# Experts and state-space stage of a decoder in one block, and half of the attention mask moved from TensorE to VectorE

**Profiler page.** How to read it: one execution, slowest core, us unless ns; L and a number is a source line. 1 busy time by engine, 2 the same in 40 slices (tenths; PEclk the granted TensorE clock), 3 DMA queues, 4 the chain that set the end, 5 groups by cost and what they waited for, 6 DMA issues and landing times. The chain is left out here.

```text
span 1976.6 us, 32958 instructions
## 1 busy us (share of the span) xinstructions
PE 1681.8 (85%) x10810; PEld 1030.6 (52%) x10810; DVE 1460.3 (74%) x2143; ACT 1144.0 (58%) x1973; POOL 1012.0 (51%) x870
## 2 busy tenths in 40 slices
PE   6999999999467777777598888988875999899997
PEld 5877787787235555643133333433332666644443
DVE  3666666566598987356199999999995999666665
ACT  3555555555378887647465566656641677444444
POOL 1222232223257776636276777677763666423433
PEclk9999999999668877779699999999997999899999
DMA  4000000000000000000021221022101000000000
GB/s 149 12 12 16 16 11 16 11 11 12 15 4 13 9 8 12 12 11 33 37 93 53 86 91 69 27 86 91 70 27 48 27 30 25 17 1 11 11 5 16
DMA packets 30951, 64.32 MB, mean 33 GB/s; under 512 B 5319, under 2 KB 18068, under 8 KB 26644
## 3 DMA queue, kind: packets, MB, share of 16 engines
q1 hardware_dynamic: 30868, 63.26, 8.8%
HBM read 48.30 MB, written 2.36 MB: 26 GB/s over the span
## 5 line engine op out<-in xcount | busy, mean ns | idle before, releaser
L1785 POOL TENSOR_TENSOR m_state<-m_state,m_c_wide 128x512 f32<-128x512 f32 x256 | 335.5, 1336 | 135.3 <-DVE m_state L2052 135.3
L241 POOL TENSOR_TENSOR probs<-probs,row_inv 128x512 f32<-128x512 f32 x128 | 133.7, 1045 | 344.3 <-DVE row_inv L449 344.3
L2052 DVE TENSOR_TENSOR_SCAN m_state<-m_decay,psum 128x1024 f32<-128x1024 f32 x128 | 292.5, 2285 | 10.8
L1867 PE MATMUL psum<-m_state,w_ident 128*128 128x512 f32 x512 | 255.9, 621 | 9.8 <-POOL m_state L1785 9.1
L1980 ACT ACTIVATE m_decay<-m_delta,m_minus_a 128x508 f32<-128x508 f32 x256 | 166.8, 710 | 114.6 <-DVE m_state L2052 77.8
L677 POOL TENSOR_TENSOR s_probs<-s_probs,s_row_inv 128x1232 f32<-128x1232 f32 x64 | 143.9, 2248 | 106.1 <-DVE s_row_inv L1034 105.9
L796 PE MATMUL psum<-w_ident,s_probs 128*77 128x128 f32 x1024 | 172.1, 312 | 23.8 <-POOL s_probs L677 13.6
L929 ACT ACTIVATE s_probsT<-psum 77x512 f32<-77x512 f32 x256 | 143.7, 589 | 58.4 <-PE psum L796 57.4
L796 PEld LDWEIGHTS psum<-w_ident,s_probs 128*77 128x77 f32 x1024 | 131.1, 168 | 77.2 <-issue 34.4
L438 DVE TENSOR_REDUCE row_max<-psum 128x4 f32<-128x512 f32 x128 | 87.7, 685 | 107.0 <-PE psum L287 106.8
L382 ACT ACTIVATE probs<-probs 128x512 f32<-128x512 f32 x128 | 81.1, 634 | 144.8 <-DVE probs L440 144.8
(11 more groups left out here) (267 smaller groups left out, 3890.8 us busy)
## 6 DMA issues: line engine op xcount, KB each, us to landing
m_c_wide<-m_c_scratch SPq DMA_DIRECT2D x32, 1024.0 KB, 6.3
x_all<-ys SPq DMA_DIRECT2D x40, 256.0 KB, 2.3
ctxTs<-in_ctxT SPq DMA_DIRECT2D x16, 154.0 KB, 2.2
xTs<-in_xT SPq DMA_DIRECT2D x8, 256.0 KB, 2.7
xs<-in_x SPq DMA_DIRECT2D x8, 256.0 KB, 2.7
s_xT<-xT_all SPq DMA_DIRECT2D x8, 256.0 KB, 2.5
out<-ys SPq DMA_DIRECT2D x8, 256.0 KB, 2.3
w_f_w<-in_f_w SPq DMA_DIRECT2D x3, 512.0 KB
```

The source lines that it names most:

```text
L241: pool.tensor_tensor(probs[:, q % 4, :, :], probs[:, q % 4, :, :], row_inv[:, q % 4, :].unsqueeze(2).broadcast_to([P, 4, P]), ALU.mult).th ...
L1785: pool.tensor_tensor(state[:, k % R, i, :], state[:, k % R, i, :], c_wide[:, k // 2 * 2 + i, :], ALU.mult)\
L1867: last = pe.matmul(sum_bank[k % 2][:, :], c.w["ident"][:, :], state[:, k % R, i, :], start=False, stop=(k // 2 == NS // 2 - 1 and i == 1))
L2052: dve.tensor_tensor_scan(state[:, k % R, :, :].rearrange("p i c -> p (i c)"), decay[:, k % RD, :, :].rearrange("p i c -> p (i c)"), drive_ ...
```

**Timings so far.**

| what | value |
|---|---|
| median of runs | 1983.91 us |
| profiled execution, its own time | 1978.41 us |
| its span | 1976.6 us |
| TensorE busy over the span | 1681.8 us (85%) |
| VectorE busy | 1460.3 us (74%) |
| ScalarE busy | 1144.0 us (58%) |
| GpSimd busy | 1012.0 us (51%) |
| from 50 to 480 us (attention): TensorE / VectorE / ScalarE busy, of 430 us | 426.84 / 275.86 / 246.99 us |
| from 950 to 1000 us: granted clock of TensorE | 0.69 |
| last norm of the experts on ScalarE (L1264) | 940.48 to 942.13 us |
| last copy of the experts to `xT_all` (L132) | 943.39 to 943.99 us |

**Reference program.**

```python
x = layernorm(x + causal_attention(x))         # 16 heads of 64
x = layernorm(x + cross_attention(x, ctx))     # 16 heads of 8, 77 context rows
x = layernorm(x + linear_experts(x))           # 8 experts, top 2
x = layernorm(x + mamba(x))                    # inner width 256, 16 states
x = layernorm(x + cross_attention(ctx, x))
x = layernorm(x + gated_experts(x))
```

```python
# causal attention
scores = einsum('bhsq,bhtq->bhst', q, k)
weights = softmax(where(causal, -inf, scores) / sqrt(64))
# linear experts
probs = softmax(x @ router_w.T); topk_vals, topk_idx = top_k(probs, 2)
topk_w = topk_vals / (topk_vals.sum(-1) + 1e-6)
out = ((x @ W[topk_idx] + probs[topk_idx]) * topk_w).sum(over the two)
# mamba: xc, z = split(x @ in_proj.T); u = silu(conv(xc) + bias)
# dt, B, C = split(u @ x_proj.T); delta = softplus(dt @ dt_proj.T + bias)
# h = exp(delta * A) * h + delta * B * u;  y = (h . C + u * D) * silu(z);  out = y @ out_proj.T
```

**Modification.** In attention, TensorE lays the mask under the even heads alone, and VectorE adds it to the bank of the odd heads in place, ahead of their row maximum. The stage of the experts and the state-space stage become one block: the set-up of the second comes at the head of the block; the experts' large buffers are taken from buffers of the second (`y`, `state`, `gate`, `du`) that it fills later; TensorE and ScalarE run the first steps of group 0's front between and ahead of the experts' last tails. In group 0 the product that used `late_bank` uses bank 0. The table preload at the head of the state-space stage is gone.

```diff
 causal_attention, TensorE
-                for half in range(2):
-                    mask = pe.matmul(score_bank[half][:, :], c.ident16[:, :], c.causal16[:, :], start=True, stop=False)
+                mask = pe.matmul(score_bank[0][:, :], c.ident16[:, :], c.causal16[:, :], start=True, stop=False)
...
                         last = pe.matmul(score_bank[half][:, m * P:(m + 1) * P], qT[rows, r, hp, :], kT[rows, r, hp, :],
-                                         start=False, stop=(m == 3))
+                                         start=(half == 1), stop=(half == 1 or m == 3))
 causal_attention, VectorE
                 src = score_bank[half][:, :].rearrange("p (m t) -> p m t", m=4)
+                if half == 1:
+                    dve.tensor_tensor(src, src, c.w["causal"][:, :].unsqueeze(1).broadcast_to([P, 4, P]), ALU.add)
+                    dve.drain()
                 dve.tensor_reduce(row_max[:, half, :], src, X, ALU.max)
 linear_experts, TensorE
                     if j == 1 and g >= 2:
                         turn(g - 2)
+        pe.wait_ge(scaled_done, B - 2)
+        following(0, 4)
         turn(NG - 2)
+        following(4, 8)
         turn(NG - 1)
 linear_experts, ScalarE
                 if g >= 1:
                     norm(g - 1)
+        following(0, 5)
         tail_act(c, act, NG - 2 + n0, c.y_bank)
+        following(5, 8)
         norm(NG - 1)
+        following(8, 9)
         tail_act(c, act, NG - 1 + n0, c.y_bank)
 experts_and_mamba
+    lent = {"rows": y, "scaled": state,
+            "routing": [half[:, i * B * E:(i + 1) * B * E] for half in halves for i in range(2)][0:6]}
+    on_sync, on_gpsimd, on_tensor, on_scalar, on_vector = linear_experts(c, sb, lent, n0 - NG)
...
+            def beside_experts(first, end):
+                for k in range(first, end):
+                    front_step(0, k, False)
+
             def front(h):
-                for k in range(U):
+                for k in range(8, U):          # TensorE; ScalarE: range(9, U)
                     front_step(h, k, False)
...
-            act.preload_act_table_set(LOG_EXP)
             act.activation(minus_a[:, :, :], c.w["m_a_log"][:, :, :], ACT.Exp).then_inc(a_exp, 1)
-            act.wait_ge(zeros_set, 1)
-            act.wait_ge(setup_done, 1)
             ones_credit(act, [(ring_free, 1)])
+            c.n0 = n0 - NG
+            on_scalar(act, beside_experts)
+            c.n0 = n0
             run(act.Fori, front, group, tail)
 VectorE, after the set-up (minus_a, in_taps, diagonal)
             last.then_inc(setup_done, 1)
+            c.n0 = n0 - NG
+            on_vector(dve)
+            c.n0 = n0
```

More of the change, by code:

```diff
@@ L1089, with __init__ @@
 class Routing:
-    def __init__(self, c, sb, pre, weight):
+    def __init__(self, c, sb, pre, weight, lent=None):
         self.c, self.weight = c, weight
         wide = [P, B, E]
-        self.shifted, self.probs, self.chosen, self.w = (sb(pre + name, wide) for name in ("shifted", "probs", "chosen", "w"))
-        self.left, self.key = sb(pre + "left", wide), sb(pre + "key", wide)
+        if lent is None:
+            self.shifted, self.probs, self.chosen, self.w = (sb(pre + name, wide) for name in ("shifted", "probs", "chosen", "w"))
+            self.left, self.key = sb(pre + "left", wide), sb(pre + "key", wide)
+        else:
+            self.shifted, self.probs, self.chosen, self.w, self.left, self.key = (
+                array.rearrange("p (b e) -> p b e", b=B) for array in lent["routing"])
         self.best, self.total, self.inverse = (sb(pre + name, [P, B]) for name in ("best", "total", "inverse"))
@@ L1160, in broadcast_weight, with linear_experts @@
                      start=True, stop=True)
-def linear_experts(c, nc, stage):
-    n0 = c.n0
+def linear_experts(c, sb, lent, n0):
     sem, bank = c.sem, c.bank
-    memory = ExitStack()
-    sb = stage_memory(nc, memory)
     S = 3
     H = E // 2
-    routing = Routing(c, sb, "e_r_", c.w["e_router"])
+    routing = Routing(c, sb, "e_r_", c.w["e_router"], lent)
     bias, top_sum = sb("e_bias", [P, B]), sb("e_top_sum", [P, B])
-    rows, scaled = sb("e_rows", [P, 2, G, P]), sb("e_scaled", [P, 2, G, H, P])
+    rows = lent["rows"].rearrange("p t (j d) -> p t j d", j=G)
+    scaled = lent["scaled"].rearrange("p r i c -> p (r i c)").rearrange("p (b j h d) -> p b j h d", b=2, j=G, h=H)
     low_done, high_done = sem("e_low_done"), sem("e_high_done")
@@ L1184, in seq @@
         return g * G + j
[L1186 to L1286, removed]
-                dve.drain()
[L1288 to L1311, removed]
-                    dve.drain()
-            def variance(g):
-                dve.wait_ge(c.resid_done, g + n0 + 2)
-                for j in range(G):
-                    dve.bn_stats(c.bn[:, j, :], rows[:, g % 2, j, :])
-                dve.drain()
-                for j in range(G):
-                    dve.bn_aggr(c.meanvar[:, j, :], c.bn[:, j, :])
-                dve.drain()
-                dve.tensor_scalar(c.minus_mean[:, :], c.meanvar[:, :, 0], -1.0, None, ALU.mult)
-                dve.tensor_scalar(c.var_eps[:, :], c.meanvar[:, :, 1], EPS, None, ALU.add).then_inc(c.var_done, 1)
-            routing.choose(dve)
-            finish()
-            for g in range(NG):
-                add_low(g, (0, 1))
-                if g >= 1:
-                    variance(g - 1)
-                add_low(g, (2, 3))
-            variance(NG - 1)
@@ L1333, in linear_experts, with on_sync, on_gpsimd, add @@
-    memory.close()
+    def on_sync(sp, following=None):
+        sp_stage(c, sp)
+    def on_gpsimd(pool, following=None):
+        def add(g, two):
+            p, some = g % 2, slice(two[0], two[-1] + 1)
+            pool.wait_ge(scaled_done, seq(g, two[-1]) + 1)
+            pool.tensor_tensor(scaled[:, p, some, 0:2, :], scaled[:, p, some, 0:2, :], scaled[:, p, some, 2:4, :], ALU.add)
+            pool.drain()
+            pool.tensor_tensor(scaled[:, p, some, 0, :], scaled[:, p, some, 0, :], scaled[:, p, some, 1, :], ALU.add)
+            pool.drain()
+            pool.wait_ge(low_added, seq(g, two[-1]) + 1)
+            last = pool.tensor_tensor(rows[:, p, some, :], rows[:, p, some, :], scaled[:, p, some, 0, :], ALU.add)
+            if two[-1] == G - 1:
+                last.then_inc(c.resid_done, 1)
+        for g in range(NG):
+            add(g, (0, 1))
+            if g > 0:
+                tail_pool(c, pool, g - 1 + n0, True)
+            add(g, (2, 3))
+        pool.wait_ge(c.y_normed, NG - 2 + n0 + 1)
+        tail_pool(c, pool, NG - 1 + n0, True)
@@ new lines, in on_tensor, with products, turn @@
+    def on_tensor(pe, following=None):
+        def products(b):
+            x = c.xT_all[:, b * P:(b + 1) * P]
+            if b >= S:
+                pe.wait_ge(low_added, b - S + 1)
+            pe.matmul(low_bank[b % S][:, :], x, experts[:, 0:H, :].rearrange("p e d -> p (e d)"), start=True, stop=True)\
+                .then_inc(low_done, 1)
+            if b >= S:
+                pe.wait_ge(scaled_done, b - S + 1)
+            pe.matmul(high_bank[b % S][:, :], x, experts[:, H:E, :].rearrange("p e d -> p (e d)"), start=True, stop=True)\
+                .then_inc(high_done, 1)
+        def turn(g):
+            pe.wait_ge(c.yT_copied, g + n0 + 1)
+            tail_pe(c, pe, g + n0, c.y_bank)
+        routing.logits(pe)
+        for g in range(NG):
+            for j in range(G):
+                products(seq(g, j))
+                if j == 1 and g >= 2:
+                    turn(g - 2)
+        pe.wait_ge(scaled_done, B - 2)
+        following(0, 4)
+        turn(NG - 2)
+        following(4, 8)
+        turn(NG - 1)
@@ new lines, in on_scalar, with scale, norm @@
+    def on_scalar(act, following=None):
+        def scale(g, j):
+            b, p = seq(g, j), g % 2
+            if j == 0 and g >= 2:
+                act.wait_ge(c.y_normed, g - 2 + n0 + 1)
+            if j == 0 and g == NG - 1:
+                stored_before(c, act)
+            act.activation(rows[:, p, j, :], c.x_all[:, b, :], ACT.Identity, bias=bias[:, b:b + 1]).then_inc(biased, 1)
+            act.wait_ge(high_done, b + 1)
+            if j == 0 and g >= 2:
+                act.wait_ge(c.resid_done, g - 2 + n0 + 2)
+            for e in range(H):
+                last = act.activation(scaled[:, p, j, e, :], high_bank[b % S][:, e * P:(e + 1) * P], ACT.Copy,
+                                      scale=routing.w[:, b, H + e:H + e + 1])
+            last.then_inc(scaled_done, 1)
+        def norm(g):
+            n = g + n0
+            act.wait_ge(c.rstd_done, n + 1)
+            act.wait_ge(c.y_stored, (n + 1) * 16)
+            act.wait_ge(c.y_transposed, n + 1)
+            for j in range(G):
+                last = act.activation(c.ys[:, j, :], rows[:, g % 2, j, :], ACT.Identity, scale=c.rstd[:, j:j + 1],
+                                      bias=c.shift[:, j:j + 1])
+            last.then_inc(c.y_normed, 1)
+        routing.exponentials(act)
```

(115 more changed lines are left out.)

**Forecast.** The prediction took TensorE to bound attention and a chain through group 0's front to bound the boundary. Attention minus 12 and boundary minus 16 sum to 28 us, so 1956 us, between 1946 and 1968.

**Effect.** The edit saved 1.1% of the run time.

The changed kernel takes 1962.12 us (median of four runs, 1960.05 to 1964.13) against 1983.08 us before. The ratio is 0.9891 with a 95% interval of 0.9878 to 0.9905, so 21 us or 1.1% were won: less than the 28 us forecast, and inside the range of 1946 to 1968 us.

The account below looks back on a forecast made before the run.

Parts of the forecast that it names:

- Boundary, forecast minus 16: Where experts end and state space begins: convolution starts near 933 us, exponential at 955, gaining 17 us, less about 1 for set-up.
- Set-up ahead of the routing, forecast plus 1: Head of the joined block: VectorE's set-up, with its 2.36 us operation, may delay the routing chain by about 1 us.
- Attention, forecast minus 12: Attention's 64 steps: removing the second mask from TensorE frees about 14 us, 2 us given back, so minus 12.
- The price of a mask on TensorE: Attention, each step: the second mask adds about 0.22 us on TensorE, about 14 us over 64 steps.
- little of the addition should come through: Attention: VectorE's added 0.69 us operation per step stays mostly hidden, as the odd heads' exponential queues behind ScalarE copies.
- the term for the steps with a norm: Attention steps that carry a norm: VectorE has less room there, so 2 us of the gain is given back.
- The rival, 1999 us: Attention: VectorE's addition delays exponentials, TensorE waits about 0.7 us more every step, 45 us in all; chance of slower 0.03.

**Why the prediction was right at the boundary and wrong in attention.**

The main cause of the 21 us is the overlap at the boundary: the first steps of the state-space front run beside the experts' last tails. With these steps moved back behind the tails, and all else as changed, the kernel took 1972.6 instead of 1962.1 us, and the stretch from the end of the first cross attention to VectorE's first `m_delta`, where it takes over what the front has worked out, 131.1 instead of 120.1 us, against 136.0 before. So the overlap holds about half of the gain, 10 to 11 us, and joining the blocks without it about 5, in which no run separates the set-up moved ahead from the rest. With both masks left on TensorE, so with the joined block alone, the kernel gained 9 to 17 us (1969.4 against 1981.6), and with the mask alone moved 3 to 9 us (1977.1 against 1981.6); within these intervals the two add up to the 21.

**Boundary, forecast minus 16: right, the moment itself partly by luck.** The convolution was to start behind the last expert product near 933 us and the front's exponential of step 8 to come at 955; they came at 935.62 and 955.50. VectorE's first `m_delta` came 15.9 us earlier counted from the end of the first cross attention (14.3 against the trace with the mask alone). Two misses offset each other here: the convolution started 2.6 us later than forecast (1.5 us of this is the later end of the routing chain; the rest is open), and from its start to the exponential it took 19.9 us where 22 had been set (23.4 before). The tails did get later (the last norm by 13.5 us), but `m_delta` came earlier all the same: the path runs through the front and not through the tails. The sixteen products of the convolution ran at a granted clock of 1.00, 2.4 GHz, right behind the experts' products; put behind the tails, after 5.51 us of waiting, they ran at 0.75, part of the time at 1.2 GHz, and took 2.3 us more.

The Trainium skill, on its page "Perfetto Trace Analysis", section "Optimization Strategy", says that stages limited by different engines may gain from being interleaved. The 11.0 us that this overlap was worth agree, though here both sides were chains of waits: from 933 to 945 us of the kernel before no engine was busy for more than 6.3 of the 12 us.

**Set-up ahead of the routing, forecast plus 1: too little, about 1.5 to 2 us.** The routing chain ended 14.6 to 15.0 us after the first cross attention in the five traces with the set-up in front and the large zeroing, and 12.8 to 13.1 us in the two kernels without the joined block. The forecast took the 2.36 us of an operation in the kernel before for VectorE's own work, and it was not VectorE's own work that cost this. An operation on 128x32 numbers took 3.26 us and the one on 128x1024 behind it 3.17 us, and both ended with GpSimd's 3.51 us zeroing; with that cut to 32 numbers a partition they took 0.33 and 1.22 us, the chain started as early as before, and it ended after 12.76 us. The 2.36 us of the kernel before had been stretched too: that operation ended at 948.27 us, and GpSimd's large zeroing and a second one behind it ran until 948.23.

The Trainium skill, on its page "SBUF — State Buffer", section "Who interferes with whom", says that a `tensor_scalar` of VectorE can take a mode that needs the port pair shared with GpSimd, and that then whoever comes second is blocked for the whole instruction; the trace agrees in the first operation, a `tensor_scalar`, stretched from 0.33 to 3.26 us. The same section says that an instruction with two inputs in SBUF does not contend with a GpSimd instruction that only writes; whether the second operation was held by the zeroing itself or by the one ahead of it, no run here separates.

**Attention, forecast minus 12: wrong in size; this is the step that failed.** With the mask alone moved the kernel gained 3 to 9 us. The price of a mask on TensorE was right (0.22 forecast): ordinary steps became 0.21 us shorter, 6.28 for 6.49 and 8.00 for 8.22 us. That little of the addition should come through in the other steps held as well. What failed is the term for the steps with a norm, which were to give back 2 us. In two of the eight steps of a group VectorE also carries the tail of the group before, and these steps became longer, 8.32 for 8.21 and 7.07 for 6.79 us. The timeline of the changed kernel in such a step shows how:

```profile
213.83 0.16 DVE L77 TENSOR_SCALAR var_eps<-meanvar 128x4 f32<-128x4 f32 x1
...
214.10 0.69 DVE L441 TENSOR_REDUCE row_max<-psum 128x4 f32<-128x512 f32 x1
...
214.87 0.69 DVE L443 TENSOR_TENSOR probs<-psum,row_max 128x512 f32<-128x512 f32 x1
...
215.59 0.63 ACT L382 ACTIVATE probs<-probs 128x512 f32<-128x512 f32 x1 [2.13 <-DVE probs L443]
...
216.13 0.58 ACT L389 ACTIVATE probsT<-psum 128x512 f32<-128x512 f32 x1
...
216.61 0.59 ACT L372 ACTIVATE qT<-psum 128x512 f32<-128x512 f32 x1
...
217.08 0.60 ACT L389 ACTIVATE probsT<-psum 128x512 f32<-128x512 f32 x1
...
217.74 1.09 PE L311 MATMUL psum<-probsT,v 128*64 128x128 f32 x16 [0.34 <-ACT probsT L389]
```

VectorE comes from the variance (213.83) straight to the row maximum, with no wait for the scores: it is late. ScalarE waits 2.13 us for the subtraction before its exponential, and three copies stand behind that exponential in its list; TensorE waits 0.34 us for the last of them. Between 60 and 440 us, six groups, such waits of TensorE come to 4.3 us in the changed kernel, 1.2 without the addition and none in the kernel before. For seven groups that is about 5.0 us (4.3 / 6 * 7), where 2 had been set.

The second thing missed: these steps had no room on VectorE already. In the kernel before it came from the variance straight to the row maximum too:

```profile
214.98 0.16 DVE L77 TENSOR_SCALAR var_eps<-meanvar 128x4 f32<-128x4 f32 x1
215.15 0.69 DVE L438 TENSOR_REDUCE row_max<-psum 128x4 f32<-128x512 f32 x1
```

Without the addition, so with the odd heads unmasked, these steps took 8.19 and 6.78 us, as before, though TensorE had a mask less. From the third step to the last, 61 steps in which 0.21 us each would give 12.8, the gain was 11.0 us without the addition and 7.1 with it. So about 1.8 us were not won even without the addition and 3.9 went to the addition, 5.7 in all where 2 had been set.

The first steps also took longer in the changed kernel's trace: 13.9 us from the first to the third step against 12.5 before. With the same attention but the front behind the tails they took 12.8 us, so 1.1 us of this is not the change.

**The rival, 1999 us, was far off.** It had the addition hold back every step by 0.7 us; in six of eight steps none of it came through, since the odd heads' exponential is queued behind copies on ScalarE in any case. In such a step of the changed kernel VectorE was done with the odd heads at 209.37 us, and their exponential began at 209.97, straight behind a copy.

**What to carry to other kernels.**

Before work is moved to an engine with room, look at its fullest step and not at its mean: here VectorE was busy for 64% of attention before, and had no room left in two of eight steps. The wait that results can turn up two engines away, since each engine works its list in order. Where one stage ends in a chain of short waits and the next begins with a chain of its own, put the second beside the first: what is delayed in the first matters only if something waits for it.

**What had not been expected of the hardware.**

A zeroing of 128x4096 numbers on GpSimd stretched an operation of VectorE on 128x32 numbers from 0.33 to 3.26 us.

The first cross attention, which no run changed, took between 339.4 and 347.5 us in the eight traces. Its shortest and longest differ in the granted clock (0.74 and 0.72) and in TensorE's busy time (243.9 and 251.6 us), while VectorE's is the same within 0.2 us (258.5 and 258.6). So two single traces differ by up to 8 us in a stage that is alike; what sets off the difference no run shows. It is the larger part of why the two profiled executions, of before and after, show 14 of the 21 us: in the one before this stage took 340.98 us, in the one after 344.56, and what follows VectorE's first `m_delta` 993.0 and 994.6.
